# Pairwise dot products: the last full group's wide stores in pieces of 7, 7, 1 and 1 rows, and the small group's stores from GpSimd

## The diff under test

The four 19-column stores of the last full group are each issued as four stores, of rows 0 to 6, 7 to 13, 14, and 15. SyncE thus issues 20 stores for that group in place of 8. The eight stores of the small group are issued by GpSimd, which had no work, with a semaphore of their own. The bytes stored and their places stay.

```diff
+PIECES = [slice(0, 7), slice(7, 14), slice(14, 15), slice(15, 16)]
...
+        last_stored = sem("last_stored")
...
+        def rows_out(first, tiles, q, rows):
+            size = ROWS * WINDOWS[q] * tiles
+            to = out[bass.ds(first * TILE_SIZE + ROWS * sum(WINDOWS[:q]) * tiles, size)]
+            return to.rearrange("(p c) -> p c", p=ROWS)[rows, :]
+
+        def windows(tiles, buffer, q, rows):
+            return packed[q + rows.start * FOURS:q + (rows.stop - 1) * FOURS + 1:FOURS, buffer,
+                          (SHARED * q + 1) * tiles:(SHARED * q + 1 + WINDOWS[q]) * tiles]
...
-            def store(first, tiles, buffer, q):
-                size = ROWS * WINDOWS[q] * tiles
-                to = out[bass.ds(first * TILE_SIZE + ROWS * sum(WINDOWS[:q]) * tiles, size)]
-                windows = packed[q:PARTITIONS:FOURS, buffer, (SHARED * q + 1) * tiles:(SHARED * q + 1 + WINDOWS[q]) * tiles]
-                sp.dma_start(to.rearrange("(p c) -> p c", p=ROWS), windows).then_inc(stored[buffer], 16)
+            def store(first, tiles, buffer, q, rows=slice(0, ROWS)):
+                sp.dma_start(rows_out(first, tiles, q, rows), windows(tiles, buffer, q, rows)).then_inc(stored[buffer], 16)
...
             for q in ORDER:
-                store((LAST_START - UNITS_PER_GROUP) * TILES_PER_UNIT, TILES_PER_GROUP, 0, q)
-            wait_copied(sp, LAST_START + LAST_UNITS)
-            for q in ORDER:
-                store(LAST_START * TILES_PER_UNIT, LAST_TILES, 1, q)
-            sp.wait_ge(stored[1], (GROUP_TURNS + 2) * FOURS * 16)
-            sp.wait_ge(stored[0], (GROUP_TURNS + 1) * FOURS * 16)
+                for rows in PIECES if q < FOURS // 2 else [slice(0, ROWS)]:
+                    store((LAST_START - UNITS_PER_GROUP) * TILES_PER_UNIT, TILES_PER_GROUP, 0, q, rows)
+            sp.wait_ge(stored[1], (GROUP_TURNS + 1) * FOURS * 16)
+
+            pieces = FOURS // 2 * (len(PIECES) + 1)
+            sp.wait_ge(stored[0], (GROUP_TURNS * FOURS + pieces) * 16)
+            sp.wait_ge(last_stored, FOURS * 16)
             for n in range(WHOLE_UNITS):
                 sp.wait_ge(whole_stored[n], 16)
+
+        @block.gpsimd
+        def _(pool):
+            wait_copied(pool, LAST_START + LAST_UNITS)
+            for q in ORDER:
+                pool.dma_start(rows_out(LAST_START * TILES_PER_UNIT, LAST_TILES, q, slice(0, ROWS)),
+                               windows(LAST_TILES, 1, q, slice(0, ROWS))).then_inc(last_stored, 16)
```

## What the kernel has to compute

```python
def reference(r_x):                       # (16384, 32, 128) float32
    dot = jnp.einsum('bnd,bmd->bnm', x, x)
    iu, ju = jnp.triu_indices(32, k=1)
    return dot[:, iu, ju]                 # (16384, 496)
```

## The kernel as it stood

| | |
|---|---|
| time, median of 3 runs | 723.99 us (723.74 to 724.19) |
| profiled execution: its time, its span | 723.84 us, 722.0 us |
| PE busy | 533.6 us (74%) |
| DVE busy, ACT busy | 482.9 us (67%), 405.5 us (56%) |
| DMA: moved, mean rate | 304.73 MB, 422 GB/s |
| chain that ended last | DMA x<-x_t 78%, PE gram 19% |

### One profiled run, no edit

One profiled execution on the slowest core, in us unless ns is written; L12 is line 12 of the kernel. 1 busy time (PEld: TensorE's weight loads), 2 busy tenths in 40 slices (PEclk: granted clock), 3 DMA queues, 4 the chain that ended last, 5 costly groups with the idle time before them and its releaser, 6 DMA issues.

```text
span 722.0 us, 36745 instructions
## 1 busy us (share of the span) xinstructions
PE 533.6 (74%) x16384; PEld 520.3 (72%) x16384; DVE 482.9 (67%) x1016; ACT 405.5 (56%) x1017; POOL 0.2 (0%) x4
## 2 busy tenths in 40 slices
PE   5876876777777776877878678686786766777765
PEld 5876876767677776877868678576786766777765
DVE  3686766668666676675767757577585766757665
ACT  3565655556555565564656646465474655645554
POOL 0000000000000000000000000000000000000000
PEclk9999999999999999998999999999999999999999
DMA  9999999999999999999999999999999999999995
GB/s 371 428 415 427 433 427 432 426 428 429 429 427 431 428 429 429 428 429 429 427 432 428 429 431 428 429 431 429 428 429 429 429 428 430 428 430 428 429 427 224
DMA packets 23660, 304.73 MB, mean 422 GB/s; under 512 B 4320, under 2 KB 4320, under 8 KB 5024
## 3 DMA queue, kind: packets, MB, share of 16 engines
q1 hardware_dynamic: 23072, 303.55, 98.9%
q10 hardware_dynamic: 576, 1.05, 0.4%
HBM read 268.44 MB, written 36.14 MB: 422 GB/s over the span
## 4 chain that ended last, share of the span: by engine, by line
DMA 78%; PE 19%; issue 1%; DVE 1%; SPq 0%; DVEq 0%
DMA x<-x_t 78%; PE gram L105 19%; DVE packed L120 0%; SPq L177 0%; DVE packed L122 0%; DVEq L67 0%; DVE whole L120 0%; SPq L184 0%; SPq L183 0%
## 5 line engine op out<-in xcount | busy, mean ns | idle before, releaser
L105 PE MATMUL gram<-x 128*64 128x64 f32 x16384 | 533.6, 229 | 181.1 <-DMA x<-x_t 153.4
L105 PEld LDWEIGHTS gram<-x 128*64 128x64 f32 x16384 | 520.3, 144 | 194.2 <-DVE packed L122 172.9
L120 DVE COPY packed<-gram 32x512 f32<-32x512 f32 x504 | 343.3, 681 | 230.7 <-PE gram L105 223.1
L120 ACT COPY packed<-gram 32x512 f32<-32x512 f32 x504 | 291.2, 578 | 306.0 <-PE gram L105 303.1
L122 DVE COPY packed<-gram 32x192 f32<-32x192 f32 x504 | 170.1, 337 | 0.0
L122 ACT COPY packed<-gram 32x192 f32<-32x192 f32 x504 | 154.3, 306 | 0.0
L120 DVE COPY whole<-gram 32x512 f32<-32x512 f32 x8 | 5.4, 681 | 2.5 <-PE gram L105 2.5
L120 ACT COPY whole<-gram 32x512 f32<-32x512 f32 x8 | 4.6, 578 | 3.5 <-PE gram L105 3.5
L120 ACT ACT_TABLE_LOAD x1 | 1.3, 1283 | 0.8 <-PEq L245 0.8
L245 POOL MEMSET const-bfloat16-1.0<- 128x1 bf16 x1 | 0.1, 102 | 0.0
L245 POOL MEMSET const-uint8-127<- 128x1 uint8 x1 | 0.1, 102 | 0.0
## 6 DMA issues: line engine op xcount, KB each, us to landing
x<-x_t SPq DMA_DIRECT2D x126, 2048.0 KB, 17.8
dots<-packed SPq DMA_DIRECT2D x60, 304.0 KB, 13.7
dots<-packed SPq DMA_DIRECT2D x60, 240.0 KB, 16.8
x<-x_t SPq DMA_DIRECT2D x4, 1024.0 KB, 11.0
whole_dots<-whole ACTq DMA_DIRECT2D x4, 256.0 KB, 7.1
dots<-packed SPq DMA_DIRECT2D x4, 152.0 KB, 15.1
dots<-packed SPq DMA_DIRECT2D x4, 120.0 KB, 16.8
dots<-packed SPq DMA_DIRECT2D x4, 76.0 KB, 2.5
```

Of the source, the lines that this page charges most:

```text
L105: last = nc.tensor.matmul(own, x[:, b, cols], x[:, b, cols], start=True, stop=True)
L120: done = copy(to[:, 0:FOURS, :, :], dots)
```

## Forecast, written ahead of the run

The prediction took one late DMA engine's transfers, with old store rows ahead of its whole rows, to bound the kernel: 723.99 - 2.6, with little given back, most likely 721.5 us, range 720.3 to 724.8.

## Timing with the edit

Run time stayed within half a per cent, up by 0.36%.

| | before | changed |
|---|---|---|
| time, median of 7 runs each, same chip | 724.12 us (723.74 to 724.98) | 726.59 us (726.46 to 727.10) |
| ratio, 95% interval | | 1.0036 (1.0025 to 1.0047) |
| profiled execution: span | 722.0 us | 724.8 us |
| last semaphore increment of a transfer | 721.55 us | 724.31 us |

What follows compares the result with a forecast made beforehand.

Steps and rivals of the forecast that it cites:

- What sets the end: End of the program: no engine waits for the changed stores; one DMA engine of sixteen ends some 3 us after fifteen.
- Which engines lose rows: 19-column stores: seven rows go to the first seven engines, which gain 86 KB, 3.4 us; nine lose 66 KB, 2.6 us.
- the condition: End of the kernel: the late DMA engine is not among the first seven, so the seven's added 3.4 us falls into idle share.
- The strongest other way: Last transfers: late engine among first seven, or lone rows all on one engine; about 726.5 us; chance of slower 0.19.
- The lone rows: Stores of one row: each cut over all sixteen engines, so nine engines keep 9.5 KB.
- GpSimd: Small group's stores: start at about 708.1 us, estimated 1 us each from GpSimd, land by about 718.5 us and hide.
- The 2.5 us to landing: Small group's stores: 2.5 us each from issue to landing, used to place their landing by about 718.5 us.

## Review

### Why the prediction was wrong

**What sets the end: right.** The prediction said that the end lies behind the engines' work, in the transfers of one DMA engine that finishes 3 us after the other fifteen. Without the four 19-column stores of the last full group the kernel took 721.04 us in place of 723.98 us, and the stretch with one busy DMA engine was gone. The prediction named the old store rows that this engine still holds as what makes it late; the trace adds that it takes them up late, as its share of the last load landed 5.0 us after the last of the other fifteen (711.72 against 706.70 us).

**Which engines lose rows: the step that failed.** The prediction took it that a store of seven rows goes to seven engines, so that the other nine lose 66 KB, 2.6 us. Its sum, 723.99 - 2.6 = 721.5 us, held only if the late engine was among the nine; the condition was written down, with no row of the profile behind it. The late engine is among the seven. With only rows 0 to 6 of these four stores issued, in one store each, the kernel took 724.12 us against 724.03 us for the kernel before, run beside it: seven engines kept their load, nine lost theirs, and nothing changed. The two stores of seven rows, four times, give the late engine 8 rows of 19 KB in place of 4. At 724 ns a row in the trace that is 2.90 us more; its last load landed 0.20 us earlier, and the kernel's last increment came 2.76 us later (721.55 to 724.31 us). These four more rows on the late engine are the main cause of the 726.59 us against 724.12 us. The strongest other way, a late engine among the seven and a time of about 726.5 us, is what happened; the chance given to any slower time was 0.19.

**The lone rows: wrong, and without effect on the time.** The stores of a single row were taken to be cut over all sixteen engines. The number of packets stayed 23,660, none of 1.2 KB, so each went whole to one engine, which thus had 16 rows in place of 4 and became the second late one. Without the lone rows the kernel took 726.77 us, no less than with them. So the nine engines carried 9.5 KB less than forecast, which gained nothing, as none of them was the last.

**GpSimd: right that it hides, its times were off.** The estimate was 1 us an issue; the eight took 4.0 us, 0.50 us each. With the issue by GpSimd as the only change the kernel took 724.07 us against 724.03 us for the kernel before. That the small stores land by about 718.5 us was wrong: their last bytes, on the late engine, landed at 721.48 us in the changed kernel (720.69 us before), ahead of the end at 724.31 us. The 2.5 us to landing that the prediction used is a median over stores that share one semaphore, and leaves out what the late engine still has to move.

The Trainium skill, "DMA: Bandwidth & Descriptors", section "Why a DMA increments its semaphore by 16 and not by 1" (the prediction gave the page a shorter name), says that a transfer issued by SyncE takes the lowest-numbered engines, as many (up to sixteen) as divide the slowest dimension that is longer than one, here the rows. The runs agree for stores of seven and of four rows: the first meets the late engine, the second doesn't, though no trace numbers the engines. For a lone row that dimension would be its 4864 numbers, and the rule as it is worded would give sixteen engines; here it went as one packet on one engine, and the measurement decides.

**Still open:** why that engine lags, which one it is (if the stores take the lowest-numbered engines, one of the fifth to the seventh), and why SyncE's issues slow when it issues the small stores behind the pieces (28 issues in 24.57 us, with 20 in 12.38 us in the changed kernel).

### What to carry to other kernels

Before transfers are moved between DMA engines, find out which engines the late one is among: the sixteen increments of a load show that one is late, and a run that leaves out part of the rows (724.12 us with seven rows kept, 721.04 us with none) shows where it is. A store of fewer rows than engines was no finer spread here but a pile on the same few each time; pieces of 7, 7, 1 and 1 rows doubled or quadrupled the rows of those engines. The DMA engine that set the time of this kernel was the one whose last load came late and whose rows behind it ended last; an average DMA share hides that. A time to landing that is taken from a semaphore shared by several stores hides it too.

### What the runs showed of the hardware

One of the sixteen DMA engines falls behind the others over most of the run, though each load of 2 MB is of 128 equal packets of 16,384 bytes. The time from the fifteenth to the sixteenth increment of a load's semaphore, in loads of one ring buffer of the kernel before:

```
load's first increment (us)   12    139   272   340   405   473   538   605   670   694
fifteenth to sixteenth (us)   0.01  0.19  0.25  0.97  1.42  2.05  2.55  3.37  3.95  5.04
```

In the changed kernel the gap grows the same way (0.13 us at 12 us, 0.19 us at 272 us, 3.77 us at 671 us). Up to about 270 us the gap stays at 0.25 us or less in this buffer and shows no growth (in another it was 1.13 us once, at 17 us). From there to 670 us it grows evenly, by about 0.9 us in 100 us, and 0.8 us more come with the last loads (4.28 us at 689 us, 5.04 us at 694 us). That it is the same engine each time is inferred from this even growth. So most of what is late at the end is a small lag that adds up over some 400 us, and not something that happens at the end. Transfers of instructions don't explain the growth: between 201 and 698 us the trace of the kernel before has none. The Trainium skill, "DMA: Bandwidth & Descriptors", section "Latency and other measured facts", says that engines 7 and 15 are usually slower, and puts it down, as a guess, to the descriptor rings of transfers that GpSimd issues. Here the lag was there in the kernel before, in which GpSimd issued none, and the late engine is one that a store of seven rows uses; the numbers of the engines are in no trace of this case.
